# Rotary exchange by a ScalarE copy in place of a second projection, with two score banks and four work banks

**Trace summary.** One profiled execution on the slowest core, in us unless ns is written; L12 is line 12 of the kernel. 1 busy time (PEld: TensorE's weight loads), 2 busy tenths in 40 slices (PEclk: granted clock), 3 DMA queues, 4 the chain that ended last, 5 costly groups with the idle time before them and its releaser, 6 DMA issues.

```text
span 841.6 us, 24643 instructions
## 1 busy us (share of the span) xinstructions
PE 769.8 (91%) x9952; PEld 504.9 (60%) x9952; DVE 663.7 (79%) x1599; ACT 487.9 (58%) x847; POOL 662.3 (79%) x715
## 2 busy tenths in 40 slices
PE   2755899999999999999999999999999999999678
PEld 1333466666666666766676667666666667677335
DVE  6866588888887888788978888888888887774674
ACT  7540365656666556656666656566656566667543
POOL 1744599989998899889898989798989999999100
PEclk9966799999999999999999999999999999999979
DMA  9331001120112110220112011301120112100233
GB/s 262 89 87 32 2 2 40 39 55 24 39 28 53 37 33 15 53 59 17 25 46 70 3 39 40 76 3 39 39 66 15 39 31 55 34 3 2 51 69 82
DMA packets 28354, 37.72 MB, mean 45 GB/s; under 512 B 8400, under 2 KB 13648, under 8 KB 28240
## 3 DMA queue, kind: packets, MB, share of 16 engines
q1 hardware_dynamic: 28240, 36.14, 17.1%
HBM read 6.69 MB, written 1.05 MB: 9 GB/s over the span
## 4 chain that ended last, share of the span: by engine, by line
PE 68%; DVE 20%; POOL 4%; ACT 4%; issue 3%; DMA 0%; ACTq 0%; DVEq 0%
PE ST L564 11%; PE ST L563 10%; PE WK L541 10%; PE OO L583 6%; PE OO L581 6%; PE OO L585 6%; DVE MP L969 4%; DVE WK L1011 3%; DVE XN L1014 3%; DVE WK L965 3%; POOL PL L1383 2%; PE WK L529 1%; PE WK L593 1%; PE WK L530 1%; PE WK L531 1%
## 5 line engine op out<-in xcount | busy, mean ns | idle before, releaser
L1383 POOL TENSOR_TENSOR PL<-PR 128x512 f16<-128x512 f32 (+3 forms) x640 | 563.9, 912 | 84.6 <-ACT PR L1229 83.0
L1229 ACT ACTIVATE PR<-ST,SC 128x512 f32<-128x512 f32 (+3 forms) x640 | 378.6, 620 | 234.5 <-PE ST L564 117.5
L969 DVE TENSOR_REDUCE MP<-WK 128x1 f32<-128x512 f32 x384 | 260.5, 685 | 81.5 <-PE WK L541 79.3
L581 PE MATMUL OO<-LS,PR 128*128 128x65 f16 x2176 | 230.8, 192 | 0.9 <-POOL PL L1383 0.7
L541 PE MATMUL WK<-KK,QS 128*128 128x512 f16 (+3 forms) x640 | 224.8, 354 | 6.2 <-DVE XN L1014 1.9
L583 PE MATMUL OO<-LS,PR 128*128 128x64 f16 x2176 | 230.4, 193 | 0.0
L585 PE MATMUL OO<-LS,PL 128*128 128x65 f16 x2176 | 229.8, 192 | 0.0
L564 PE MATMUL ST<-QM,KL 65*128 65x512 f16 (+3 forms) x640 | 223.8, 350 | 0.0
L563 PE MATMUL ST<-QS,KK 128*128 128x512 f16 (+3 forms) x640 | 222.7, 348 | 0.0
L581 PEld LDWEIGHTS OO<-LS,PR 128*128 128x128 bf16 x2176 | 201.7, 97 | 28.6 <-POOL PL L1383 1.2
L583 PEld LDWEIGHTS OO<-LS,PR 128*128 128x128 bf16 x2176 | 200.1, 97 | 23.1
(11 more groups left out here) (230 smaller groups left out, 826.3 us busy)
## 6 DMA issues: line engine op xcount, KB each, us to landing
KK<-SG SPq DMA_DIRECT2D x128, 64.0 KB, 2.0
QS<-SG SPq DMA_DIRECT2D x120, 64.0 KB, 2.0
QM<-SG SPq DMA_DIRECT2D x60, 64.0 KB, 2.0
KL<-SG SPq DMA_DIRECT2D x60, 64.0 KB, 2.0
SG<-COS SPq DMA_DIRECT2D x16, 128.0 KB, 2.3
X<-x SPq DMA_DIRECT2D x4, 256.0 KB, 4.1
COS<-cosT SPq DMA_DIRECT2D x2, 512.0 KB, 11.1
SIN<-sinT SPq DMA_DIRECT2D x2, 512.0 KB, 12.4
```

Of the source, the lines that this page charges most:

```text
L581: pe.matmul(o, PH[:, b, j, ts], LS[:, k0 + j, 0:L + 1], start=(k0 + j + t == 0), stop=False, skip_group_check=True)
L969: v.tensor_reduce(best, WK[:, bank_of(n), 0:w], AX.X, ALU.max).then_inc(piece_done, 1)
L1229: act.activation(PR[:, g % PBUF, j, n0:CH], ST[:, scores_bank(g, j), n0:CH], ACT.Exp, scale=SC[:, 0:1]).then_inc(probs_ready, 1)
L1383: pool.tensor_tensor(PL[:, b, j, n0:CH], PR[:, b, j, n0:CH], PH[:, b, j, n0:CH], ALU.subtract)\
```

**Old kernel.**

| what | us |
|---|---|
| time, median of 3 (lowest to highest) | 840.7 (839.68 to 843.55) |
| the profiled execution: its own time / its span | 843.37 / 841.6 |
| TensorE matmuls busy | 769.8 (91%) |
| VectorE busy | 663.7 (79%) |
| GpSimd busy | 662.3 (79%) |
| ScalarE busy | 487.9 (58%) |
| chain that ended last: TensorE / VectorE / GpSimd / ScalarE | 68% / 20% / 4% / 4% |

**Task.**

```python
def _rotate_half(x):
    d = x.shape[-1] // 2
    return jnp.concatenate([-x[..., d:], x[..., :d]], axis=-1)
...
q = jnp.einsum('bsd,qd->bsq', x, wq).reshape(B, S, H, D).transpose(0, 2, 1, 3)
k = jnp.einsum('bsl,ql->bsq', kv_latent, w_k_up).reshape(B, S, H, D).transpose(0, 2, 1, 3)
...
q = q * cos + _rotate_half(q) * sin
k = k * cos + _rotate_half(k) * sin
scores = jnp.einsum('bhsd,bhtd->bhst', q, k) / jnp.sqrt(jnp.float32(D))
...                                   # causal mask, softmax
out = jnp.einsum('bhst,bhtd->bhsd', probs, v)
```

**Modification.** In the loop only the plain projection is left. ScalarE copies its two halves of 64 partitions, exchanged, into the next bank of the ring (kind "swap"); VectorE then does its three operations together, one slot later, and waits for that copy first. The slots of the rotary steps move from 0, 3, 7, 10, 14, 17, 21, 24 to 0, 3, 9, 13, 15, 19, 21, 23. One score bank becomes a work bank in the loop: the j-th score tile of a unit is always in bank j and waits for the exponential of the same tile of the unit before. The prologue keeps both projections and three work banks.

```diff
-WORK_BANKS = 3
+WORK_BANKS, FIRST_WORK_BANKS = 4, 3
-ROPE_SLOTS = tuple(7 * k // 2 for k in range(ROPES))
+ROPE_SLOTS = (0, 3, 9, 13, 15, 19, 21, 23)
...
-    for swapped in range(2):
-        if rope_of_slot(w, swapped):
-            k, pair = rope_of_slot(w, swapped)
-            second.append(("rope", 2 * k + swapped, 2 * pair))
+    if rope_of_slot(w, 0):
+        k, pair = rope_of_slot(w, 0)
+        second += [("rope", 2 * k, 2 * pair), ("swap", 2 * k + 1, 2 * pair)]
...
+RING = [0] + [1 + (len(PROLOGUE) + j) % FIRST_WORK_BANKS for j in range(FIRST_WORK_BANKS)]
+BANKS = [1 + n % FIRST_WORK_BANKS if n < len(PROLOGUE) else RING[(n - len(PROLOGUE)) % WORK_BANKS]
+         for *_, n in ALL_WORKS]
...
-        ST = ps("ST", [P, 3, CH])
+        ST = ps("ST", [P, 2, CH])
...
         def scores_bank(g, j):
 
-            return (2 * g + j) % 3
+            return j
...
-                if 2 * g + j >= 3:
-                    pe.wait_ge(probs_ready, 2 * g + j - 2)
+                if g:
+                    pe.wait_ge(probs_ready, 2 * g + j - 1)
...
             def work(kind, a, e, n):
-                if n >= WORK_BANKS:
-                    pe.wait_ge(*bank_read(*ALL_WORKS[n - WORK_BANKS][:3]))
+                if kind == "swap":
+                    return
+                if bank_user(n) is not None:
+                    pe.wait_ge(*bank_read(*ALL_WORKS[bank_user(n)][:3]))
...
+            def turned_halves(k, pair_, n):
+
+                m, c = pair_ * ROPES + k, ROPE_PARTS[k][1]
+                cs, plain, swapped = slice(c * CH, (c + 1) * CH), WK[:, bank_of(n), :], WK[:, bank_of(n + 1), :]
+                rb = RB[:, k % RB_BUFS, :]
+                v.wait_ge(rope_moved, m - ROPES + 1)
+                v.wait_ge(low_ready, m - (RB_BUFS - 1))
+                v.tensor_tensor(rb, plain, COS[:, cs], ALU.mult).then_inc(rope_product, 1)
+                v.tensor_tensor(swapped, swapped, SIN[:, cs], ALU.mult).then_inc(rope_swapped, 1)
+                v.wait_ge(rope_swapped, m + 1)
+                v.wait_ge(rope_product, 2 * m + 1)
+                v.tensor_tensor(rb, swapped, rb, ALU.add).then_inc(rope_product, 1)
...
                 first, second = WORKS[w]
                 works(first)
+                if rope_of_slot(w, 1):
+                    k, pair_ = rope_of_slot(w, 1)
+                    turned_halves(k, pair_, *(n for kind, *_, n in WORKS[w - 1][1] if kind == "rope"))
                 works(second)
...
+            def swap_halves(k, pair_, n):
+
+                act.wait_ge(rope_ready, 2 * ROPES + (pair_ - 1) * ROPES + k + 1)
+                act.wait_ge(*bank_read(*ALL_WORKS[bank_user(n + 1)][:3]))
+                for half in range(2):
+                    moved = act.activation(WK[64 * half:64 * half + 64, bank_of(n + 1), :],
+                                           WK[64 - 64 * half:P - 64 * half, bank_of(n), :], ACT.Copy)
+                moved.then_inc(rope_moved, 1)
...
                 if w + LAG < TOTAL:
                     probs(w + LAG)
+                if rope_of_slot(w, 0):
+                    k, pair_ = rope_of_slot(w, 0)
+                    swap_halves(k, pair_, *(n for kind, *_, n in WORKS[w][1] if kind == "rope"))
```

More of the change, by code:

```diff
@@ L220, in build @@
         TH = PL[:, :, :, :].bitcast(F32).rearrange("p b j n -> p b (j n)")
-        B4 = (ST[:, 0, :], ST[:, 1, :], ST[:, 2, :], WK[:, 2, :])
-        LAT_BANKS = (ST[:, 0, :], ST[:, 1, :], ST[:, 2, :], RS)
+        B4 = (ST[:, 0, :], ST[:, 1, :], WK[:, 0, :], WK[:, 3, :])
+        LAT_BANKS = (ST[:, 0, :], ST[:, 1, :], WK[:, 0, :], RS)
         LATS_BANKS = tuple(bank.bitcast(F16) for bank in (OU, RS))
         GG_BANKS = (OU, RS)
-        ZT_BANKS = (ST[:, 0, :], ST[:, 1, :], ST[:, 2, :], ST[:, 0, :])
-        XM = (OU, ST[:, 2, :])
+        ZT_BANKS = (ST[:, 0, :], ST[:, 1, :], WK[:, 0, :], ST[:, 0, :])
+        XM = (OU, WK[:, 0, :])
         FFN_BANKS = (OU, RS, OU, RS)
[L228 to L231, removed]
+        LAST_BANKS = [WK[:, bank, :] for bank in BANKS[-4:]]
+        E4 = (ST[:, 0, :], ST[:, 1, :], LAST_BANKS[0], LAST_BANKS[2])
+        NB = (OU, RS, LAST_BANKS[1], LAST_BANKS[3])
         PH = PR[:, :, :, :].bitcast(BF16).rearrange("p b j (n two) -> p b j n two", two=2)[:, :, :, :, 1]
@@ L264, in build @@
         turned, out_ready = sem("turned"), sem("out_ready")
-        rope_product, rope_swapped = sem("rope_product"), sem("rope_swapped")
+        rope_product, rope_swapped, rope_moved = sem("rope_product"), sem("rope_swapped"), sem("rope_moved")
         high_ready, low_ready = sem("high_ready"), sem("low_ready")
@@ L296, in bank_of, with bank_user @@
         def bank_of(n):
-            return n % WORK_BANKS
+            return BANKS[n]
+        def bank_user(n):
+            return max((b for b in range(n) if BANKS[b] == BANKS[n]), default=None)
         def scores_bank(g, j):
-            return (2 * g + j) % 3
+            return j
         def chunk(e, c):
@@ L307, in bank_read @@
         def bank_read(kind, a, e):
-            if kind == "rope":
+            if kind in ("rope", "swap"):
                 return rope_product, e // 2 * (2 * ROPES) + a + 1
@@ L672, in work @@
             def work(kind, a, e, n):
-                if n >= WORK_BANKS:
-                    pe.wait_ge(*bank_read(*ALL_WORKS[n - WORK_BANKS][:3]))
+                if kind == "swap":
+                    return
+                if bank_user(n) is not None:
+                    pe.wait_ge(*bank_read(*ALL_WORKS[bank_user(n)][:3]))
                 if kind == "rope":
-                    rope(*ROPE_PARTS[a // 2], n, e // 2, a % 2)
+                    rope(*ROPE_PARTS[a // 2], n, e // 2)
                 elif kind == "mrow":
@@ L711, in _ @@
             for n, (kind, a) in enumerate(PROLOGUE):
-                if n >= WORK_BANKS:
-                    was, b = PROLOGUE[n - WORK_BANKS]
+                if n >= FIRST_WORK_BANKS:
+                    was, b = PROLOGUE[n - FIRST_WORK_BANKS]
                     pe.wait_ge({"rope": rope_product, "max": piece_done, "mrow": mt_copied}[was], b + 1)
@@ L717, in _ @@
                     pe.wait_ge(w0_ready, kind_ + 1)
-                    if bank_of(n) == 2:
+                    if bank_of(n) == 3:
                         pe.wait_ge(xt_copied, NCH)
@@ L1001, in add_out, with rotate @@
                                        op0=ALU.mult, op1=ALU.add).then_inc(acc_ready, 1)
-            def rotate(c, k, pair_, swapped, bank, rb=RB):
-                cs, m = slice(c * CH, (c + 1) * CH), pair_ * ROPES + k
-                n = 2 * m + swapped
+            def rotate(c, k, swapped, bank, rb):
+                cs, n = slice(c * CH, (c + 1) * CH), 2 * k + swapped
                 v.wait_ge(rope_ready, n + 1)
@@ L1011, in rotate @@
                     v.tensor_tensor(WK[:, bank, :], WK[:, bank, :], SIN[:, cs], ALU.mult).then_inc(rope_swapped, 1)
-                    v.wait_ge(rope_swapped, m + 1)
+                    v.wait_ge(rope_swapped, k + 1)
                     v.wait_ge(rope_product, n)
@@ L1016, in rotate @@
                 else:
-                    if m >= RB_BUFS:
-                        v.wait_ge(low_ready, m - (RB_BUFS - 1))
+                    if k >= RB_BUFS:
+                        v.wait_ge(low_ready, k - (RB_BUFS - 1))
                     v.tensor_tensor(rb[:, k % RB_BUFS, :], WK[:, bank, :], COS[:, cs], ALU.mult).then_inc(rope_product, 1)
+            def turned_halves(k, pair_, n):
[9 more added lines that the diff above has]
+                v.tensor_tensor(rb, swapped, rb, ALU.add).then_inc(rope_product, 1)
             def works(uses):
                 for kind, a, e, n in uses:
-                    if kind == "rope":
-                        rotate(ROPE_PARTS[a // 2][1], a // 2, e // 2, a % 2, bank_of(n))
-                    elif kind == "max":
+                    if kind == "max":
                         t, k, _ = PIECES[a]
@@ L1087, in _ @@
                 if kind == "rope":
-                    rotate(a // 2 % NCH, a // 2, 0, a % 2, bank_of(n), RB0)
+                    rotate(a // 2 % NCH, a // 2, a % 2, bank_of(n), RB0)
                     if a % 2 and 0 <= a // 2 - 1 < NCH:
```

**Forecast.** The prediction took TensorE to bound the loop, busy 648.7 of 660 us. Its terms were -29 - 8 + 17 + 7 = -13 us, that gain reduced by about 3 us for the score banks, giving 831 us, range 815 to 849.

**After the run.** Run time went up by 4.9%.

The changed kernel takes 882.64 us (median; 879.3 to 891.44), against 840.19 us before in the same series: a ratio of 1.0494, 95% interval 1.0448 to 1.0539, so 42 us slower. The profiled execution has a span of 878.8 us.

A forecast was written before the change was run, and what follows sets the result against it.

The forecast's parts named there:

- TensorE sets the pace and loses 29 us of matmuls: Loop: TensorE, busy 648.7 of 660 us, drops 140 second-projection matmuls at 0.21 us, saving 29 us.
- The stall on the work banks, priced at 0.3 us a step and 17 us in all: Rotary steps hold two of four work banks; a later work waits about 0.6 us at half of 56 steps: 17 us lost.
- 8 of the 12.6 us that TensorE waited for rotary sums before would go: Loop: most of TensorE's 12.6 us of waiting on rotary additions could go, entered as 8 us saved.
- ScalarE has room for the copies: Loop: ScalarE, busy 406 of 660 us, can take two copies a step, 0.63 us each, 71 us in all.
- Two score banks cost little: Loop: score banks cost little, since an exponential has over one slot less its own 0.65 us; late rounding takes say 3 us.
- 5 to 8 us because GpSimd, at 597 us, fills a shorter loop: Loop: GpSimd's 597 us of work over a shorter loop should cost another 5 to 8 us, entered as 7.
- The other side, every step stalling TensorE by 0.8 us, 849 us: ScalarE's rounding awaits the late addition, delaying exponentials that free score banks: 45 us against 37 gained, about 849 us; slower 0.28.

**Why the change made the kernel slower, and where the prediction failed.**

The main cause: each rotary step keeps two work banks for too long. Two neighbouring banks of a ring of four are taken in one slot. VectorE does its three operations in one piece in the next slot, and only after ScalarE's copies, which stand in ScalarE's queue behind an exponential. Both banks stay taken meanwhile, and the score pieces whose row maxima VectorE takes, next in TensorE's order, wait for a bank: the matmuls waited 55.1 us for rotary operations.

Taken alone, each of the two parts is worth 33 to 42 us. With a step in one piece, both projections still on TensorE and no copies, the kernel took 883.91 us, a ratio to the kernel before of 1.0458 (1.0401 to 1.0514), where the same banks with the two halves of a step in separate slots, as before, gave 0.9960 (0.9936 to 0.9984): 5.0%, or 42 us. And the changed kernel with nothing but its copies moved one exponential earlier took 851.31 us, a ratio of 1.0099: 3.95%, or 33 us, came back. Against them stand the projections left out. One way to add it up, in ratios: -0.4% for the banks, +5.0% for the step in one piece, -2.9% for the projections left out (1.0458 to 1.0170), +3.2% for the copies (1.0170 to 1.0494), together the measured +4.9%. Two of these steps carry a second difference: the run in one piece also had the new slots, and the run without copies did the sine product before the cosine product. With the copies made one exponential earlier and not left out, the last two terms are -3.6% (1.0458 to 1.0099) and +3.95% (1.0099 to 1.0494).

Point by point:

- **TensorE sets the pace and loses 29 us of matmuls: held.** With the three operations in one piece and no copies, leaving out the 140 matmuls of the second projections (and doing the sine product first) took the kernel from 883.91 to 856.79 us, 27 us.
- **The stall on the work banks, priced at 0.3 us a step and 17 us in all: this is the step that failed.** The mechanism was named, two held banks and a late sum, but not its size. The prediction laid out its timing for an undisturbed slot and counted one wait, for the sum, of 0.6 us at half of the 56 steps. The matmuls of the changed kernel waited for the sum 55 times, 0.57 us each, 31.4 us in all, and a second wait, for the cosine product, took 23.7 us in 27 times, up to 2.0 us at once. That is 55.1 us against 1.9 us before, or 0.95 us a step; the weight loads waited 83.5 us against 12.6, 1.3 us a step. The second wait comes from the ring, which returns to the projection's bank one work before it returns to the copies' bank. With VectorE's start put off until the copies are done that bank was late for 52 weight loads (33.3 us); with both projections on TensorE and no copies it was late for 20 (16.9 us).
- **8 of the 12.6 us that TensorE waited for rotary sums before would go: failed.** They were waits of weight loads. The matmuls of the kernel before waited 1.9 us for these sums, so there was little to gain:

```profile
PE WK L541 <- DVE XN L1014: 1.9, 7, 0.3
```

  They showed instead that the ring of work banks was tight at the rotary steps, and the same wait grew.
- **ScalarE has room for the copies: right, and beside the point.** They took 0.57 us each, a little under the 0.63 us forecast. But they stand in its queue behind the second exponential, and VectorE waited 15.8 us for them. Without copies the kernel took 856.79 us, 3.2% or 27 us less; with the copies moved ahead of the second exponential it took 851.31 us, 33 us less, although the weight loads then waited 36.6 us for the score banks. The prediction had this delay in its timing but no term for it.
- **Two score banks cost little: held.** With two score banks and four work banks alone, all else as before, the kernel took 839.53 us. In the changed kernel the weight loads waited 8.4 us for a score bank, where the prediction put 3 us on them.
- **5 to 8 us because GpSimd, at 597 us, fills a shorter loop: not seen.** Its work was the same 600 us in a loop that became longer, not shorter, and TensorE's matmuls waited 0.2 us for it in all.
- **The other side, every step stalling TensorE by 0.8 us, 849 us: nearer in size (0.95 us a step was measured), but by luck, since its mechanism did not show.** It put the stall down to ScalarE's rounding, which waits for the late sum and holds back the exponentials that free the score banks. The rounding waited 53.1 us for the sum, little more than before, and no matmul waited for a score bank; the work banks made the stall. At 882.64 us the kernel was 34 us above this figure too. Before, the rounding's wait was:

```profile
ACT SG L1220 <- DVE XN L1014: 47.2, 56, 1.5
```

A smaller part of the loss goes through TensorE's clock. These are lines of the timeline of the changed kernel, and then the busy time of a stretch in it, with the granted clock third from the right:

```profile
188.19 0.39 PE L546 MATMUL WK<-KK,QS 128*128 128x512 f16 x1 [2.00 <-DVE XN L1034]
189.52 0.39 PE L546 MATMUL WK<-KK,QS 128*128 128x512 f16 x1 [0.29 <-DVE XN L1038]
...
191.77 0.62 PE L546 MATMUL WK<-KK,QS 128*128 128x512 f16 x1
```

```profile
core 0: us, PE busy (x) PEld busy (x) DVE busy (x) ACT busy (x) POOL busy (x), PEclk, DMA share, GB/s
190.10:193.50 3.40, 3.40 (x44) 3.11 (x42) 2.16 (x6) 0.88 (x3) 2.48 (x4) 0.51 0.32 77
241.30:244.60 3.30, 3.30 (x27) 1.85 (x25) 1.31 (x3) 1.89 (x4) 1.12 (x2) 0.51 0.00 0
```

After two waits for one step, of 2.00 and 0.29 us, the clock was at the lower of its two levels, 1.2 GHz, and the same matmul took 0.62 in place of 0.39 us. There are six such stretches between 100 and 780 us, 3.2 to 3.4 us each at about half the clock and each behind two waits for one step (2.00 and about 0.29 us, or 0.80 and 0.94 us); before, the granted clock was 1.00 from 100 to 780 us. I estimate the cost from this at 6 x 3.4 / 2, about 10 us, which follow from the waits.

What stays open: which half of "one piece" weighs more, the projections together or VectorE's operations together, since no run separated them, and what the new slots do to a step that is split over two slots. A cosine product ahead of the copies, which would free the projection's bank earlier, was not tried.

**What to carry to other kernels.**

Where several engines pass work through a small ring of buffers in program order, count how long one step holds its buffers, from first write to last read, and how many works later the ring returns to them; busy shares do not show it. Work taken off the busiest engine can cost more than it saves if it moves to an engine where it queues behind something else and the buffers are held for longer. An existing wait on a ring, however short, is a reason to expect the wait to grow when a step gets longer, and splitting a step over two slots can be worth more than saving part of it.

**What the runs showed of the hardware.**

A VectorE product of two 128x512 f32 tiles took 0.69 us with one input in PSUM; with both in SBUF, with a busy GpSimd beside it, it took 0.69 to 1.62 us, 1154 ns on average, and a sum with both inputs in SBUF 1000 ns on average. The Trainium skill, GPSIMD Engine Reference, section Specifications, says that GpSimd's SBUF interfaces are shared with VectorE and that VectorE instructions with two SBUF inputs contend there. The traces agree, with 1154 against 689 ns, and the six of the 56 sums that ran while GpSimd was idle all took 0.69 us; no run took GpSimd's work away to prove it.

Half the partitions did not halve a ScalarE copy: 64x512 from PSUM to PSUM took 570 ns, 128x512 to f16 in SBUF 594 to 630 ns, so the exchange in two halves cost nearly twice one full copy.
